# The last two norms of a four-layer block folded into matmuls, exponential and update, with a new order in the tail

### What is the reference?

```python
def _layernorm(x, axis=-1, eps=1e-05):
    m = jnp.mean(x, axis=axis, keepdims=True)
    v = jnp.var(x, axis=axis, keepdims=True)
    return (x - m) / jnp.sqrt(v + eps)
...
# L2 attention: 16 heads of 8, its result added to x
# L2 feed-forward ("norm 2" of the kernel ahead of it)
xr = mu_r * x + (1.0 - mu_r) * x_prev          # x_prev: the row before
xk = mu_k * x + (1.0 - mu_k) * x_prev
out = sigmoid(xr @ W_r.T) * (square(relu(xk @ W_k.T)) @ W_v.T)
# L3 attention ("norm 3"), one head; the result is transposed ahead of Wp
attn = softmax((m_q @ Wq) @ (m_kv @ Wk).T * 0.25)
x = swapaxes(attn @ (m_kv @ Wv), 1, 2) @ Wp + bp
# L3 feed-forward ("norm m"): FFT, sparse complex weight, inverse FFT
y = real(ifft(fft(x) @ w)) + bias              # linear: y = x @ whole + bias
# after each part: x = x + tanh(g) * part
```

### What was edited?

Norm 3 and norm m write no normalised rows any more. TensorE turns the raw rows of `x` (`turn`); the subtraction of the mean is in the weights, which are multiplied at setup by `centre`, the identity less 1/128 in every place, with its sign turned (`setup_centred`). The inverse root of norm 3 goes into the scale and the bias of the exponential, that of norm m into a per-row scale `scale_m` in the last update, which becomes four operations instead of one. The bias of the last part, which was a matmul, becomes a GpSimd addition onto `x`. The scores and softmax of a group move one step earlier, the layer 3 feed-forward too, probabilities get two buffers, three PSUM banks get other pairs of users, and the order on every engine is new. Below, most removed lines are left out; they stand in the functions above. The feed-forward of the tail's group 0 is put into steps 35 to 41 of the attention. (In the diff, `update_2` and `mix` hold what `vector` held; `scale`, `take_keys` and `take_gates` what `scalar` held.)

```diff
@@ -1573,7 +1573,7 @@
...
         self.ps_s, self.ps_y, self.ps_m = wide(banks["o"]), wide(banks["n"]), wide(banks["y"])
         spare = before.parts_t[2][:].rearrange("p s r t -> p (s r t)").bitcast(F32).rearrange("p (k j t) -> p k j t", j=GB, t=T)
 
...
+    def setup_centred(self, pe):
+        pe.wait_ge(self.kept, 2)
+        pe.wait_ge(self.rest_ready, 4)
+        pe.matmul(self.ps_y[:, 2:4].rearrange("p k o -> p (k o)"), self.centre[:], self.raw[:].rearrange("p k o -> p (k o)"),
+                  start=True, stop=True).then_inc(self.made, 1)
 
...
+    def setup_scalar_centred(self, act):
+        act.wait_ge(self.made, 3)
+        act.activation(self.qk_w[:], self.ps_y[:, 2], ACT.Copy)
+        act.activation(self.whole[:], self.ps_y[:, 3], ACT.Copy).then_inc(self.kept, 1)
 
     def setup_gpsimd(self, pool):
+        pool.tensor_scalar(self.centre[:], self.g["ident"], 1.0 / D, None, ALU.subtract).then_inc(self.rest_ready, 1)
...
+    def normalise(self, eng, n):
+        reach(eng, self.rows_2_ready, n)
+        reach(eng, self.turned_2, n - 1)
+        eng.wait_ge(self.norm_2.ready, n + 1)
         for j in range(GB):
             b = GB * n + j
-            last = eng.tensor_scalar(rows[:, j], self.x[:, b, :], norm.mean(b), norm.scale(b), ALU.subtract, ALU.mult)
-        last.then_inc(ready, 1)
-
...
+    def square(self, pool, n):
+        pool.wait_ge(self.relu_ready, n + 1)
+        pool.tensor_tensor(self.relu[:], self.relu[:], self.relu[:], ALU.mult).then_inc(self.squared, 1)
+
+    def add_bias(self, pool, n):
+        rows = self.x[:, GB * n:GB * n + GB, :]
+        pool.wait_ge(self.norm_m.ready, n + 1)
+        pool.tensor_scalar(self.scale_m[:], self.norm_m.rstd[:, GB * n:GB * n + GB], self.tg[:, 7:8], None, ALU.mult)\
+            .then_inc(self.scale_ready, 1)
+        pool.wait_ge(self.turned_m, n + 1)
+        pool.tensor_tensor(rows, rows, self.add_m[:].unsqueeze(1).to_broadcast([T, GB, D]), ALU.add).then_inc(self.biased, 1)
 
     def gpsimd(self, pool, t):
+        n = self.at(t, 1)
+        if n is not None:
+            self.norm_3.invert(pool, n, n + 1)
+        n = self.at(t, -1)
+        if n is not None and n > 1:
+            self.normalise(pool, n)
         n = self.at(t, 0)
...
+        if n is not None and n > 0:
+            self.square(pool, n)
         n = self.at(t, 2)
         if n is not None:
             self.norm_m.invert(pool, n, n + 1)
+            reach(pool, self.xm_ready, n)
+            self.add_bias(pool, n)
+
+    def mix(self, dve, n):
+        dve.wait_ge(self.scaled, n + 1)
+        dve.scalar_tensor_tensor(self.xk[:, :, 1:T], self.ps_f[:, :, 0:T - 1], self.rest[:, 1:2], self.xk[:, :, 1:T],
+                                 ALU.mult, ALU.add).then_inc(self.xk_ready, 1)
+        dve.scalar_tensor_tensor(self.xr[:, :, 1:T], self.ps_f[:, :, 0:T - 1], self.rest[:, 0:1], self.xr[:, :, 1:T],
+                                 ALU.mult, ALU.add).then_inc(self.xr_ready, 1)
+
+    def update_2(self, dve, n):
+        rows = self.x[:, GB * n:GB * n + GB, :]
+        dve.wait_ge(self.v2_made, n + 1)
+        dve.wait_ge(self.gate_ready, n + 1)
+        dve.scalar_tensor_tensor(self.gated[:], self.gate[:], 1.0, self.ps_kv, ALU.add, ALU.mult).then_inc(self.gated_ready, 1)
+        dve.wait_ge(self.gated_ready, n + 1)
+        dve.scalar_tensor_tensor(rows, self.gated[:], self.half_tg[:], rows, ALU.mult, ALU.add).then_inc(self.x2_ready, 1)
+
+    def stats_3(self, dve, n):
+        dve.wait_ge(self.x2_ready, n + 1)
+        self.norm_3.row_stats(dve, n)
+
+    def update_m(self, dve, n):
+        dve.wait_ge(self.m_ready, n + 1)
+        dve.wait_ge(self.scale_ready, n + 1)
+        dve.wait_ge(self.biased, n + 1)
+        for j in range(GB):
+            rows = self.x[:, GB * n + j, :]
+            last = dve.scalar_tensor_tensor(rows, self.ps_m[:, j], self.scale_m[:, j:j + 1], rows, ALU.mult, ALU.add)
+        last.then_inc(self.xm_ready, 1)
+
+    def vector(self, dve, t):
+        n = self.at(t, 3)
+        if n is not None:
+            self.update_m(dve, n)
         n = self.at(t, 0)
-        if n is not None:
-            self.norm_3.invert(pool, n, n + 1)
-
...
+        if n is not None and n > 0:
+            self.mix(dve, n)
+        n = self.at(t, 1)
         if n is not None:
             dve.wait_ge(self.s_ready, n + 1)
             reach(dve, self.exp_ready, n)
             dve.tensor_reduce(self.top[:], self.ps_s, AX.X, ALU.max).then_inc(self.top_step, 1)
...
             dve.wait_ge(self.norm_3.ready, n + 1)
...
+            dve.scalar_tensor_tensor(self.top[:], self.top[:], -1.0, self.norm_3.rstd[:, GB * n:GB * n + GB], ALU.mult, ALU.mult)\
+               .then_inc(self.top_ready, 1)
         n = self.at(t, 2)
         if n is not None:
             rows = self.x[:, GB * n:GB * n + GB, :]
@@ -1719,70 +1756,76 @@
             dve.scalar_tensor_tensor(rows, self.ps_y, self.tg[:, 3:4], rows, ALU.mult, ALU.add).then_inc(self.x3_ready, 1)
             dve.wait_ge(self.x3_ready, n + 1)
             self.norm_m.row_stats(dve, n)
...
+        n = self.at(t, 1)
+        if n is not None:
+            dve.wait_ge(self.exp_ready, n + 1)
+            dve.reciprocal(self.share[:], self.total[:]).then_inc(self.share_ready, 1)
+            dve.wait_ge(self.share_ready, n + 1)
+            probs = self.probs[n % 2]
+            dve.tensor_tensor(probs, probs, self.share[:].unsqueeze(2).to_broadcast([T, GB, T]), ALU.mult).then_inc(self.normed_ready, 1)
         n = self.at(t, 0)
...
+        if n is not None and n > 0:
+            self.update_2(dve, n)
+            self.stats_3(dve, n)
...
+            act.activation(self.v[n % 2][:], self.ps_rv, ACT.Copy).then_inc(self.v_ready, 1)
+            act.wait_ge(self.q_made, n + 1)
+            reach(act, self.s_ready, n)
+            act.activation(self.q_t, self.ps_pq, ACT.Copy).then_inc(self.q_ready, 1)
         n = self.at(t, 0)
...
+        if n is not None and n > 0:
+            self.take_keys(act, n)
+        n = self.at(t, 1)
+        if n is not None:
+            act.wait_ge(self.top_ready, n + 1)
+            reach(act, self.mix_made, n - 1)
+            probs = self.probs[n % 2]
+            for j in range(GB):
+                last = act.activation(probs[:, j], self.ps_s[:, j], ACT.Exp, bias=self.top[:, j:j + 1],
+                                      scale=self.norm_3.scale(GB * n + j), accum_out=self.total[:, j:j + 1])
+            last.then_inc(self.exp_ready, 1)
         n = self.at(t, 2)
...
         if n is not None:
             act.wait_ge(self.turned_m, n + 1)
             reach(act, self.m_ready, n)
             act.activation(self.xs_m, self.ps_x, ACT.Copy).then_inc(self.xs_m_ready, 1)
...
+        n = self.at(t, 0)
+        if n is not None and n > 0:
+            self.take_gates(act, n)
...
+    def turn(self, pe, n, updated, turned):
+        pe.wait_ge(updated, n + 1)
+        for j in range(GB):
+            last = pe.transpose(self.ps_x[:, j], self.x[:, GB * n + j, :], self.g["ident"])
+        last.then_inc(turned, 1)
 
     def tensor(self, pe, t):
         g, w = self.g, self.w
+        n = self.at(t, 1)
+        if n is not None:
+            if n == 0:
+                pe.wait_ge(self.before.probs_ready, 2 * B)
+            reach(pe, self.xs_m_ready, n - 1)
+            self.turn(pe, n, self.x2_ready, self.turned_3)
         n = self.at(t, 0)
         if n is not None and n > 0:
             self.front(pe, n)
+        n = self.at(t, 2)
+        if n is not None:
+            pe.wait_ge(self.normed_ready, n + 1)
+            pe.wait_ge(self.q_ready, n + 1)
+            for j in range(GB):
+                last = pe.matmul(self.ps_pq[:, j], self.probs[n % 2][:, j], w["p3"], start=True, stop=True)
+            last.then_inc(self.mix_made, 1)
         n = self.at(t, 1)
         if n is not None:
             pe.wait_ge(self.ctx_in[n % 2], 16 * (n // 2 + 1))
             pe.wait_ge(self.gate_ready, n + 1)
             for j in range(GB):
-                last = pe.matmul(self.ps_vr[:, j], self.cs[n % 2][:, j], w["v3"], start=True, stop=True)
+                last = pe.matmul(self.ps_rv[:, j], self.cs[n % 2][:, j], w["v3"], start=True, stop=True)
             last.then_inc(self.v_made, 1)
+            pe.wait_ge(self.xs_3_ready, n + 1)
+            reach(pe, self.mix_ready, n)
+            pe.matmul(self.ps_pq.rearrange("p j t -> p (j t)"), self.qk_w[:], self.xs_3.rearrange("d j t -> d (j t)"),
+                      start=True, stop=True).then_inc(self.q_made, 1)
         n = self.at(t, 0)
         if n is not None and n > 0:
             self.keys(pe, n)
...
+        n = self.at(t, 1)
+        if n is not None:
+            pe.wait_ge(self.q_ready, n + 1)
+            if n == 0:
+                pe.wait_ge(self.before.out_h_ready, B)
+            reach(pe, self.exp_ready, n)
+            for j in range(GB):
```

(165 more changed lines are left out.)

97 lines of the change are left out of this document (23 added, 74 removed).

### What does the profiler show before the change?

One profiled execution on the slowest core, in us unless ns is written; L12 is line 12 of the kernel. 1 busy time (PEld: TensorE's weight loads), 2 busy tenths in 40 slices (PEclk: granted clock), 3 DMA queues, 4 the chain that ended last, 5 costly groups with the idle time before them and its releaser, 6 DMA issues. The chain is left out here.

```text
span 870.7 us, 20852 instructions
## 1 busy us (share of the span) xinstructions
PE 726.1 (83%) x7956; PEld 499.9 (57%) x7959; DVE 585.1 (67%) x1484; ACT 405.4 (47%) x730; POOL 368.8 (42%) x847
## 2 busy tenths in 40 slices
PE   3499899998999999997995663569999997778774
PEld 1266676765666666666784132346777674566653
DVE  3577677865677766663587976247887773677863
ACT  3256677663222222222762264347667763444431
POOL 4676565752001010102562016286557464566630
PEclk9999999999999999997997577559999998999996
DMA  5657643305444444311100000334444400010100
GB/s 147 187 162 220 179 143 130 93 4 114 85 97 98 99 99 90 75 33 36 38 25 0 0 1 24 121 123 148 149 145 135 138 26 1 13 38 25 50 25 24
DMA packets 67779, 72.72 MB, mean 84 GB/s; under 512 B 5008, under 2 KB 54880, under 8 KB 67424
## 3 DMA queue, kind: packets, MB, share of 16 engines
q1 hardware_dynamic: 66960, 67.43, 28.1%
q10 hardware_dynamic: 720, 3.95, 1.3%
HBM read 56.42 MB, written 14.94 MB: 82 GB/s over the span
## 5 line engine op out<-in xcount | busy, mean ns | idle before, releaser
L82 POOL TENSOR_SCALAR n_eps_var<-n_mv 128x4 f32<-128x4 f32 (+2 forms) x29 | 8.7, 299 | 233.0 <-DVE n_mv L73 219.5
L302 DVE TENSOR_REDUCE a_rowmax<-a_ps_s 128x8 f32<-128x1024 f32 x64 | 78.2, 1222 | 25.8 <-PE a_ps_s L404 24.4
L302 DVE TENSOR_REDUCE a_rowmax<-ps_s 128x8 f32<-128x1024 f32 x64 | 78.1, 1220 | 24.2 <-PE ps_s L404 23.3
L662 ACT ACTIVATE m_silu<-ps_s 128x512 f32<-128x512 f32 x64 | 38.2, 597 | 117.0 <-PE ps_e L700 115.5
L344 ACT ACTIVATE a_probs<-a_ps_e 128x1024 f32<-128x1024 f32 x64 | 65.6, 1024 | 28.1 <-PE a_ps_e L422 24.7
L344 ACT ACTIVATE a_probs<-ps_e 128x1024 f32<-128x1024 f32 x64 | 65.6, 1025 | 28.0 <-PE ps_e L422 24.8
L623 DVE TENSOR_TENSOR m_prod<-m_silu,ps_e 128x512 f32<-128x512 f32 x64 | 43.8, 684 | 49.0 <-ACT m_silu L662 49.0
L699 PE MATMUL ps_s<-m_xs,wp 128*128 128x512 f32 x128 | 66.2, 599 | 0.0
L700 PE MATMUL ps_e<-m_xs,wp 128*128 128x512 f32 x128 | 65.4, 592 | 0.0
L628 DVE TENSOR_TENSOR m_hid<-m_prod,a_parts_t 128x512 f32<-128x512 f32 x64 | 44.3, 693 | 7.0
L275 POOL TENSOR_TENSOR a_negmax<-a_zeros,a_rowmax 128x16 bf16<-128x16 f32 x64 | 14.2, 222 | 79.0 <-DVE a_rowmax L302 79.0
(11 more groups left out here) (381 smaller groups left out, 1929.7 us busy)
## 6 DMA issues: line engine op xcount, KB each, us to landing
a_parts_t<-scratch SPq DMA_DIRECT2D x192, 128.0 KB, 3.0
a_parts_t<-combine SPq DMA_DIRECT2D x16, 768.0 KB, 10.2
scratch<-a_k_parts SPq DMA_DIRECT2D x16, 384.0 KB, 2.6
scratch<-a_q_parts SPq DMA_DIRECT2D x16, 384.0 KB, 3.1
a_ctx_b<-ctx_t SPq DMA_DIRECT2D x16, 256.0 KB, 3.3
a_parts_t<-combine SPq DMA_DIRECT2D x16, 256.0 KB, 4.2
x<-x_in SPq DMA_DIRECT2D x8, 256.0 KB, 4.1
a_cs<-ctx_t SPq DMA_DIRECT2D x8, 256.0 KB, 2.7
```

What stands on the lines that cost most here:

```text
L302: dve.tensor_reduce(self.rowmax[n % self.BUFS][:, :, 4 * half:4 * half + 4], self.ps_s, AX.X, ALU.max).then_inc(self.max_ready, 1)
L662: act.activation(self.silu[k % 2][:], self.ps_g[k % 2], ACT.Silu).then_inc(self.silu_ready, 1)
```

### How fast was the old version?

| | before |
|---|---|
| median of 3 runs | 874.72 us (873.63 to 879.66) |
| the profiled execution's own time | 872.51 us |
| its span | 870.7 us |
| TensorE busy, mean granted clock | 726.1 us (83%), 0.922 |
| VectorE busy | 585.1 us (67%) |
| ScalarE busy | 405.4 us (47%) |
| GpSimd busy | 368.8 us (42%) |
| tail, from the first update of `x` in it to the last | 739.1 to 867.3 us |

### What happened to the run time?

Change in run time: -3.0%.

The changed kernel takes 849.86 us (median of 4 runs, 847.54 to 850.26) against 876.85 us (873.63 to 879.66) for the kernel before on the same chip: a ratio of 0.970, 95% interval 0.966 to 0.974. The forecast was 850 us.

The account below looks back on a forecast made before the run. The tail was taken as bound by a loop through its engines, not one engine; steps 8 us, end 11 us and start 5 us less sum to 24 to 25 us less: 850 us, range 841 to 862 us (8 in 10).

Parts of the forecast that it names:

- the end: From the last gated update on: 34 us for three steps becomes about 22 us for two and a short update; 11 us less.
- the start: First gated update moves beside the attention's last; attention lengthens 2 to 3 us, setup may cost 1 us; 5 us less.
- the seven steps: From the first gated update of x to the eighth, 13.56 us each before; about 8 us less in all.
- the steady step: One tail step: turned rows, scores, layer 3 update, statistics, gated update and statistics again, in about 12.3 us.
- The premise that failed: In each tail step TensorE's turns wait behind VectorE's eight normalised tiles; the change takes these 2.86 us off VectorE.
- the forecast's own loop: Tail loop through turned rows, scores, layer 3 update, statistics and gated update, estimated at about 12.3 us a step.
- the GpSimd term: GpSimd's inverse chains, normalised rows, square and bias addition in each step: about 10.8 us with gaps, close under 12.3 us.
- The way to the other side: GpSimd's inverses, rows, square and bias addition as loop, 15 us a step: about 888 us; slower by over 1%: 0.02.

### Why was the prediction right, and where its terms were off?

**The whole.** 850 us was forecast and 849.86 measured, against 876.85 us for the kernel before. The forecast sum was 24 to 25 us off the 874.72 us known then; one more run of the kernel before moved its median to 876.85, so the medians lie 27.0 us apart. The two profiled executions lie 22.3 us apart: the end gave 11.0 us of this, the start 6.9, the seven steps 4.4.

**The main cause** is a new order that the fold of norm 3 makes possible, more than the work it saves. The raw rows can be turned as soon as `x` is updated. So turn, queries and scores of a group now stand at the head of the step, its softmax fits into the same step, and what follows the last gated update is nearly one step shorter. The plainest number is at the end: the queries of the last group are there 3.6 us after its gated update instead of 11.9 us, 8.3 of the 11.0 us that the end lost. What they waited for before was not norm 3's chain, as the timeline of the kernel before shows. VectorE had written the last normalised tile at 841.35 us, but the turn (L1868) stood in TensorE's fixed order behind the layer 3 product of the group before (L1861), which ended at 843.9 us, and the queries (L1886) behind the last part's bias and product:

```profile
839.21 2.14 DVE L1658 TENSOR_SCALAR a_parts_t<-x,n_mv,n_rstd 128x128 f32<-128x128 f32 x8
...
841.98 1.93 PE L1861 MATMUL a_ps_n<-a_parts_t,t_v 128*128 128x128 f32 x8
...
843.75 0.60 PE L1868 MATMUL a_ps_e<-wp,a_parts_t 128*128 128x128 f32 x4
...
845.59 1.02 PE L1886 MATMUL a_ps_s<-a_parts_t,t_qk_w 128*128 128x512 f32 x2
```

That the new order needs the fold is shown by a run: with the fold of norm 3 undone, the turn put later in TensorE's step to fit and the rest of the new order kept, the kernel took 908.4 us, 58.6 us more than the changed one, part of it at a lower granted clock, and more than the kernel before. What the fold would bring in the old order was not run. By the chain of waits before it would be little in the steady step; this is argued and not shown.

**The premise that failed.** The prediction had TensorE's turns wait behind VectorE's eight normalised tiles, 2.86 us in each step. The trace of the kernel before does not show that. In the steady step these tiles are on no part of the chain of waits; in the whole tail TensorE waited for them twice, 1.3 us in the first step and 4.5 us in the last. As busy time the tiles went, but they are not what shortened the steps. With norm m's rows written by VectorE again and its product one step later the steady step was 12.50 us against 12.35. That kernel took 857.2 us; its profiled execution has 3.0 us of the difference in the tail and 2.6 us ahead of the attention, the latter unexplained.

**The end, forecast 11 us less, measured 11.0.** From the last gated update to the end of the span it is 25.7 us instead of 36.7. Read in both traces: from the last gated update's end to the end of the queries' matmul 11.9 us before and 3.6 after; from there to the end of the layer 3 product 10.8 and 9.4 us; from there to the end of the layer 3 update 0.8 and 2.4, because the last update of the group before stands in front; from there to the last update's end 9.8 and 6.9 us. Together 11.1 us. Part of this is the clock, which the forecast did not have. TensorE's granted clock was 0.74 from 834 to 868 us before and is 0.85 from 822.7 us to the end after. Four groups of eight products on the chain before took 1.9 to 2.1 us, where such a group takes 1.16 us at full clock: some 3.5 us, an estimate from these durations, which the chain after does not have. The forecast's own figures (34 us less 22 us) give 12 us; measured from the last gated update to the last update's end it was 34.0 and 23.0 us.

**The steady step, forecast about 12.3 us, measured 12.35 against 13.6 before: the number is luck.** The forecast had the loop of scores, layer 3 update, statistics and gated update set the step, with GpSimd close under it. The loop that sets it goes from the layer 3 update through statistics, norm m's inverse, its scale and the bias addition on GpSimd to the last update, the mix, keys, scores and the layer 3 product. With the addition done twice the step rose by 1.35 us to 13.70, and the time to 860.5 us. With it left out the step fell to 11.82 us, where the chain of waits is the forecast's own loop: it was estimated half a microsecond too long, and that is just what the other loop adds. What was mis-sized is the GpSimd term. Busy time of 10.8 us (10.35 measured) was weighed against a step of 12.3 us, where the way through GpSimd and back had to be added up from the layer 3 update on. The bias addition was also put at the 1.04 us of the square and took 1.27 us; the kernel before has an addition of two tiles of this size on GpSimd (L1230), at 1.28 us.

**The seven steps, forecast 8 us less, measured 4.4.** This is the term that was off most. Seven times the steady gain is about 9 us, but the first step took 15.9 us, against 11.9 us before. Lifting the first group moved its end to the place where GpSimd still had norm 2's last inverse, norm 3's first and 3.14 us of rows ahead of the square; TensorE was idle for 4.7 us, and the granted clock was 0.75 from 740 to 750 us. With the square alone put ahead of the rows that step took 13.25 us, but the next one took 1.2 us of it back. Two of the steps before, at a clock of 0.89 and 0.88, were 1.3 and 0.7 us longer than the rest; the middle steps after ran at 1.00.

**The start, forecast 5 us less, measured 6.9 between the profiles.** The first gated update comes 10.5 us earlier against the attention's last, the attention takes 2.7 us longer (2 to 3 were allowed for), and 0.9 us came ahead of it. Most of this is the other side of the long first step: with the first group's feed-forward put back behind the attention the time was 851.6 us, not to be told from 849.86 by the intervals, and from the attention's first update to the end only 2.9 us were lost in the profile, since the first step fell to 10.9 us. Start and steps together were forecast at 13 us and gave 11.3; two errors of opposite sign, +1.9 and -3.6 us, are how the sum came out.

**The way to the other side** that was feared was GpSimd as the loop, at 15 us a step. A loop through GpSimd does set the step, but at 12.35 us, and GpSimd itself is busy for 10.35 us of it.

### What carries over to other kernels?

Before you credit a fold with the operations that it takes off a busy engine, follow the chain of waits of the kernel before: here the tiles taken off were not on it. What the fold bought was the freedom to put the turn right behind the update. Then add up the whole way back through the slow engine, with the operations that the change adds there, before you call its busy time "close under" the step. When a group is lifted into the stage before, ask what each engine's queue still holds ahead of it there; the first step may give back most of what the lift hides. In the last steps of a pipeline little overlaps, so a step less of depth can be worth more there (11.0 us here) than all the steps before it together (4.4 us).

### What did the runs show of the hardware?

- In the two places read here a VectorE operation with two inputs in SBUF and a GpSimd operation that reads SBUF did not run side by side. GpSimd's addition of epsilon on 128 x 4 values took 0.79 us instead of 0.23 when it began together with VectorE's 0.69 us product of two SBUF tiles, once in every steady step and on the chain that sets it. With norm m's rows written again it went the other way: VectorE's 128 x 4 operation took 1.13 us instead of 0.16 and ended with GpSimd's square. The Trainium skill, "SBUF — State Buffer", section "Who interferes with whom", says that a VectorE instruction with two SBUF inputs contends with a GpSimd instruction that reads SBUF and that the one which comes second waits; the trace agrees in both directions.
- With the fold of norm 3 undone TensorE was idle for 5.4 us ahead of the turn in one step, and its granted clock was 0.50 (its level of 1.2 GHz) from 796 to 806 us; eight matmuls took 2.07 us there. In the next step it was idle for 4.7 us, the clock was 0.50 from 816 to 820 us and 1.00 from 822 us, and the same eight took 1.16 us. The changed kernel had 1.00 from 775 to 800 us, with no wait of TensorE over 1.1 us in its steady steps. A wait on another engine costs more than its own length there.
